# mLSTM stage of a fused four-layer kernel: masked queries at half width, score products in row groups, row normalisation on ScalarE

## The diff under test

- A second mask `blk4` is made from `blk`: its two halves added, 128 partitions x 4. A partition is now marked in one of 4 columns, which partitions 0 to 63 and 64 to 127 use for different heads. `qx` shrinks from 8 to 4 copies of 128 columns for each chunk.
- `scores` takes 64 partitions at a time (row group g): for each chunk, group and sequence one product of 64 x 64 weights with 4 x 64 columns. Group g writes bank `ps_q[g]`, chunk c its half of it.
- `weights` reads bank g, so that its heads are 4 of each chunk; it waits for both exponentials ahead of the first product. `exps` waits for the products of the tile two back at once.
- The row normalisation goes from VectorE to ScalarE: an activation with Identity, with the same scale and bias for each row, behind take(t+2) in the body and ahead of the loop for the first three tiles.
- EPS is added with a tensor_tensor from a tile `eps_t`, made by a memset on VectorE ahead of the loop.

```
+        blk4 = st.sb("blk4", [P, HC // 2])
...
+                    c.link(nc.gpsimd.tensor_tensor(blk4[:], blk[:, 0:HC // 2], blk[:, HC // 2:], ALU.add))
...
-            qx = [sm.sb(f"qx{u}", [P, DC, HC, P]) for u in range(2)]
+            HH, ROWS = HC // 2, P // 2
+            qx = [sm.sb(f"qx{u}", [P, DC, HH, P]) for u in range(2)]
+            eps_t = sm.sb("eps_t", [P, HN])
...
-                            nc.gpsimd.tensor_tensor(qx[u][:, c], tl.xc[k % 4][:, c:c + 1, :].to_broadcast([P, HC, P]),
-                                                    blk[:].rearrange("p (h o) -> p h o", o=1).to_broadcast([P, HC, P]), ALU.mult).then_inc(qx_ready, 1)
+                            nc.gpsimd.tensor_tensor(qx[u][:, c], tl.xc[k % 4][:, c:c + 1, :].to_broadcast([P, HH, P]),
+                                                    blk4[:].rearrange("p (h o) -> p h o", o=1).to_broadcast([P, HH, P]), ALU.mult).then_inc(qx_ready, 1)
...
                     def scores(r, k):
                         t, u = 4 * r + k, k % 2
                         for c in range(DC):
-                            at(pe, qx_ready, 2 * t + c + 1)
-                            at(pe, c_ready, 2 * t + c + 3)
-                            for b in range(2):
-                                half = slice(S * b, S * (b + 1))
-                                ins = nc.tensor.matmul(ps_q[c][half, :], tl.xc[k % 4][:, DC + c, half], qx[u][:, c, :, half], start=True, stop=True)
+                            at(pe, qx_ready, 2 * t + c + 1, alone=True)
+                            for g in range(2):
+                                if c == 0:
+                                    at(pe, c_ready, 2 * t + g + 3, alone=True)
+                                rows = slice(ROWS * g, ROWS * (g + 1))
+                                for b in range(2):
+                                    half = slice(S * b, S * (b + 1))
+                                    ins = nc.tensor.matmul(ps_q[g][half, c * HH * S:(c + 1) * HH * S], tl.xc[k % 4][rows, DC + c, half],
+                                                           qx[u][rows, c, :, half], start=True, stop=True, skip_group_check=True)
                         ins.then_inc(qk_done, 1)
...
+                    def norm(r, k):
+                        t = 4 * r + k
+                        at(act, tl.turned, t + 1)
+                        nc.scalar.activation(tl.xn[k % 2][:], flat(env.x[:, bass.ds(t, 1), :]), ACT.Identity, bias=env.nmr[:, bass.ds(t, 1)],
+                                             scale=env.rstd[:, bass.ds(t, 1)]).then_inc(tl.xn_ready, 1)
...
                         for c in range(DC):
-                            at(act, c_ready, 2 * t + c + 1)
+                            at(act, c_ready, 2 * t + 2)
                             nc.scalar.activation(e_sb[u][:, c, :], ps_e[c][:], ACT.Exp).then_inc(e_ready, 1)
...
                             tl.take(act, r, k + 2)
+                        if not isinstance(t, int) or t + 3 < NT:
+                            norm(r, k + 3)
                         if not isinstance(t, int) or t + 1 < NT:
                             exps(r, k + 1)
...
+                    norm(0, 0)
+                    norm(0, 1)
                     tl.take(act, 0, 0)
+                    norm(0, 2)
                     tl.take(act, 0, 1)
...
-                        for ch in range(DC):
-                            at(vec, e_ready, 2 * t + ch + 3)
-                            nc.vector.tensor_tensor(flat(c_sb[u][:, ch * HC:(ch + 1) * HC, :]), ps_q[ch][:], e_sb[u][:, ch, :], ALU.mult).then_inc(c_ready, 1)
+                        at(vec, e_ready, 2 * t + 4)
+                        for g in range(2):
+                            nc.vector.tensor_tensor(c_sb[u][:].rearrange("p (c g j) s -> p g c (j s)", c=DC, g=2)[:, g],
+                                                    ps_q[g][:].rearrange("p (c n) -> p c n", c=DC),
+                                                    e_sb[u][:].rearrange("p c (g n) -> p g c n", g=2)[:, g], ALU.mult).then_inc(c_ready, 1)
...
-                        c.link(nc.vector.tensor_scalar(nrm[:], nrm[:], EPS, None, ALU.add))
+                        c.link(nc.vector.tensor_tensor(nrm[:], nrm[:], eps_t[:], ALU.add))
...
-                        if not isinstance(t, int) or t + 3 < NT:
-                            tl.norm(vec, c, r, k + 3)
                         if not isinstance(t, int) or t + 1 < NT:
                             weights(r, k + 1)
...
-                    for k in range(3):
-                        tl.norm(vec, c, 0, k)
+                    c.link(nc.vector.memset(eps_t[:], EPS))
                     weights(0, 0)
```

## The computation

```
D  = exp(log_D - max_log_D)                       # causal gates, per head, 64 x 64
qk = einsum('bhsd,bhtd->bhst', qh, kh) / sqrt(dh)
C  = qk * D
normalizer = max(abs(C.sum(-1)), exp(-max_log_D))
h  = einsum('bhst,bhtd->bhsd', C / (normalizer + EPS), vh)
hn = (h - mean(h)) * rsqrt(var(h) + EPS) * ln_scale
```

## Where the time went without the edit

| | |
|---|---|
| median of 3 runs | 3515.44 us (3513.55 to 3516.16) |
| the profiled execution | 3512.57 us, its span 3510.8 us |
| busy in the whole span | TensorE 81%, VectorE 55%, ScalarE 40%, GpSimd 26% |
| l1m in the span | from about 1169 to 1402 us |
| mean granted TensorE clock | 0.906 of full speed |

### Profiler output for the unedited kernel

One profiled execution on the slowest core, in us unless ns is written; L12 is line 12 of the kernel. 1 busy time (PEld: TensorE's weight loads), 2 busy tenths in 40 slices (PEclk: granted clock), 3 DMA queues, 4 the chain that ended last, 5 costly groups with the idle time before them and its releaser, 6 DMA issues. The chain is left out here.

```text
span 3510.8 us, 65234 instructions
## 1 busy us (share of the span) xinstructions
PE 2844.3 (81%) x20739; PEld 1979.0 (56%) x20771; DVE 1937.1 (55%) x3917; ACT 1417.3 (40%) x3151; POOL 922.1 (26%) x866
## 2 busy tenths in 40 slices
PE   1999999996878476389967666967647999999998
PEld 0344444444766233366645556857526888888886
DVE  7899999992652577631166541164554344444333
ACT  0677777775223233233323324513322333333332
POOL 3122222100010565230121051074231322223322
PEclk9999999998999788589987578988878999999999
DMA  6133333313301100311122013432123222222222
GB/s 190 37 106 105 106 106 101 100 52 129 77 15 38 30 21 12 111 48 55 63 75 81 1 79 118 139 96 59 48 97 102 70 69 74 70 73 71 73 75 65
DMA packets 255162, 266.53 MB, mean 76 GB/s; under 512 B 51011, under 2 KB 207328, under 8 KB 254966
## 3 DMA queue, kind: packets, MB, share of 16 engines
q1 hardware_dynamic: 245750, 238.84, 22.7%
q0 software_dynamic: 9216, 25.12, 2.1%
HBM read 184.69 MB, written 83.76 MB: 76 GB/s over the span
## 5 line engine op out<-in xcount | busy, mean ns | idle before, releaser
L683 DVE TENSOR_REDUCE l0a_mx<-l0a_ps_a 128x4 f32<-128x1024 f32 x512 | 597.0, 1217 | 57.1 <-PE l0a_ps_a L559 50.7
L648 ACT ACTIVATE l0a_pr<-l0a_ps_e 128x512 f32<-128x512 f32 x1024 | 534.2, 600 | 115.6 <-PE l0a_ps_e L570 115.4
L3578 POOL TENSOR_TENSOR x_res<-x_res,l3f_wb 128x512 f32<-128x512 f32 x192 | 249.2, 1298 | 652.1 <-ACT x_res L3541 572.8
L3627 DVE TENSOR_TENSOR x_res<-x_res,l3f_ps_u 128x512 f32<-128x512 f32 x192 | 132.2, 688 | 367.8 <-POOL x_res L3578 367.5
L570 PE MATMUL l0a_ps_e<-l0a_q,l0a_k 128*128 128x256 bf16 x2048 | 324.5, 277 | 4.9 <-ACT l0a_pr L648 4.9
L3444 PE MATMUL l3f_ps_g<-l3f_xt,l3e_gate 128*128 128x512 f32 x1152 | 303.8, 399 | 0.0
L3547 ACT ACTIVATE l3f_hh<-x_res 128x512 fp32r<-128x512 f32 x192 | 121.4, 632 | 442.7 <-DVE x_res L3627 442.7
L3444 PE MATMUL l3f_ps_u<-l3f_xt,l3e_up 128*128 128x512 f32 x1152 | 293.7, 390 | 0.0
L586 PE MATMUL l0a_ps_m<-l0a_pr,l0a_v 128*20 128x256 f32 x4096 | 272.4, 384 | 0.1
L570 PEld LDWEIGHTS l0a_ps_e<-l0a_q,l0a_k 128*128 128x128 bf16 x2048 | 146.2, 97 | 196.4 <-ACT l0a_pr L648 129.4
L3472 PE MATMUL l3f_ps_y<-l3f_hh,l3e_down 128*128 128x512 f32 x768 | 238.2, 391 | 16.5 <-DVE l3f_hl L3633 16.5
(11 more groups left out here) (540 smaller groups left out, 5156.3 us busy)
## 6 DMA issues: line engine op xcount, KB each, us to landing
l3f_wb<-l_token_weights SPq DMA_DIRECT2D x128, 192.0 KB, 2.8
l3f_wb<-l_token_weights SPq DMA_DIRECT2D x128, 128.0 KB, 3.0
l0a_q<-l0a_qs SPq DMA_DIRECT2D x128, 96.0 KB
l0a_k<-l0a_ks SPq DMA_DIRECT2D x128, 96.0 KB
slots_in<-zero SPq DMA_DIRECT2D x1, 10240.0 KB, 33.0
l2e_xi<-slots_in SPq DMA_DIRECT2D x80, 128.0 KB, 2.1
slots_out<-l2e_yo SPq DMA_DIRECT2D x80, 128.0 KB, 1.7
l3f_wb<-l_token_weights SPq DMA_DIRECT2D x128, 64.0 KB, 2.6
```

Of the source, the lines that this page charges most:

```text
L648: nc.scalar.activation(pr[(i % 2) * G + g][:], ps_e[n % EB][:], ACT.Exp).then_inc(e_done, 1)
L683: nc.vector.tensor_reduce(mx[t % 2][:, :, 2 * gp:2 * gp + 2, i].rearrange("p c g -> p g c"), ps_a[gp][:], AX.X, ALU.max).then_inc(a_free, 1)
L3578: nc.gpsimd.tensor_tensor(h(n), h(n), wb[n % 2][:], ALU.mult).then_inc(m_done, 1)
L3627: nc.vector.tensor_tensor(h(n), h(n), ps_u[n % 2][:], ALU.mult).then_inc(h_done, 1)
```

## Timing with the edit

The kernel now needs 1.6% less time.

The changed kernel takes 3456.8 us (median of 4 runs, 3453.64 to 3461.12) against 3515.65: ratio 0.9837, 95% interval 0.9825 to 0.9849. The forecast was 3462.

What follows compares the result with a forecast made beforehand. VectorE was taken to bound the mLSTM stage: 28 tiles in 146.1 us instead of 198.06 save 52.0; tail 1.4, head 1.7, low clock -2 make 53.1. From 3515.44 that gives 3462 us, range 3453 to 3482.

Steps and rivals of the forecast that it cites:

- VectorE as the bound, before and after: mLSTM stage: VectorE sets the tile, busy 40.52 of 50 us before; afterwards it would still be named its own releaser.
- The plain tile: Tile without a hardware-loop turn, product to product: 4.68 + 0.33 + 0.03 us, against 7.05 before.
- the gap: VectorE's pause between last reduction and next product: 0.33 us (0.29 to 0.45), 1.07 us at a loop turn.
- Prices: Instruction times: normalisation on ScalarE 0.62 us, each half-width query 1.04, EPS step 0.17 plus 0.03 held, scores about 1.1.
- Head and tail: Stage's start and end: first query pair 1.7 us sooner; last EPS step 0.17 instead of 1.60 us, worth 1.4 once.
- Low clock: Tiles at TensorE's lower clock level, where its loop takes 4.7 to 5.7 us: 2 us charged in all.
- Masked queries: GpSimd's queries at half width, 1.04 us each instead of 1.886: off the path, by itself worth nothing in steady state.
- First rival: ScalarE and TensorE's loop takes over at 4.88 us, 5.25 with loop turns; some 3471 us, chance 0.12.
- EPS rival: VectorE's EPS step still waits for GpSimd's queries, 0.5 us back in 21 tiles: 11 us, 3473; chance 0.10.
- Row groups: TensorE's scores in two groups side by side: 1.94 us to about 1.1, worth nothing at full clock.
- the second rival: Row groups run one after the other: 15 us given back at the lower clock level, 3475; chance 0.08.
- Table loads: Slower rival: Identity outside ScalarE's Exp and Copy table set, two 1.283 us loads a tile, 3533 us; chance 0.04.

## Afterwards

### Why the prediction was right, and where it was off

- **VectorE as the bound, before and after**: right. It names itself as releaser in all 28 tiles after the change and in 26 before; the other two name the scores, at the end of stretches of 6.8 us at the lower clock (0.50), and come no later than others (gaps of 0.42 and 0.41 us). ScalarE with 0.5 us more work changes nothing; VectorE with 1.03 us less moves the bound to the scores.
- **The plain tile**: 5.04 predicted, 4.97 measured. The term off is the gap, taken as 0.33 and measured at 0.23; at the loop turn 1.07 against 0.77. The rest of the tile came to 4.74 with the EPS step, against 4.71. So 28 tiles came out shorter by 21 x 0.07 + 7 x 0.23 = 3.1 us (4.97 against 5.04, 5.52 against 5.75; measured 146.1 - 143.3 = 2.8). The prediction took the new gap to be one of the two old ones; the trace had no plain tile without a normalisation, and the ends of 0.29 and 0.45 did not hold the gap.
- **Prices**: normalisation 0.62 predicted, 0.59 measured (the Trainium skill, "ScalarE: Activation LUTs", section "Rules for kernel authors", would have kept this step on VectorE; the run with the normalisation alone, 38.5 us shorter, decides against it here). Queries 1.04, measured 1.04. EPS held 0.03, measured 0.06. Scores about 1.1: 1.09 outside the hardware loop (at 1328.09), 1.32 inside it, where two of the sixteen matmuls start at once and the next two 0.24 us later, while outside it four start at once; why they start late there was not tried.
- **Head and tail**: 1.7 and 1.4 predicted, 13.94 - 11.69 = 2.25 and 6.05 - 4.63 = 1.42 measured. The head's term is the one of the two that was mis-sized: it counted the first pair of queries, and 1.64 us came ahead of the first product, but another 0.61 came between the first and the second.
- **Low clock**: 2 us charged, none lost; the granted clock over the 28 tiles was 1.00. With the 2.8 us of the tiles and 0.55 of the head, these 2 us make up the 5.3 us by which the stage (58.4 saved) did better than the sum (53.1). All three erred to the same side.
- **Masked queries**, "by itself this is worth nothing there": wrong, though it did not enter the sum. Half width and row groups alone saved 25.8 us, because the normalisation left on VectorE is held by one GpSimd instruction, and that was half as long (0.81 against 1.76 us). The prediction's own reading of the earlier trace rows had this mechanism.
- **First rival**: its sum was wrong. I added whole instructions that overlap, and got 5.25 us; the run without centring shows the loop at about 4.24 us or less. It had more margin than the 0.12 suggested.
- **EPS rival**: its mechanism is right, its condition was not met. The new form waits as the old one does; half-width queries end 0.2 us after the step starts (1256.58 against 1256.38).
- **Row groups** ran beside each other, so the second rival falls: the same columns took 1.94 us in the earlier trace rows. "Worth nothing at full clock" fits what was run: with the normalisation alone the old scores set no tile at full clock, at tiles of 5.17 us, and three at the lower one, for 1.14 + 1.01 + 0.77 = 2.9 us in all. Leaving the row groups alone out of the change, with its tiles of 4.97 us, was not tried.
- **Table loads**: none in the stage, so the slower rival falls.
- **What no part of the prediction had**: the centring is the next step that GpSimd can hold. It did not decide here, since the queries end before it; at full width it costs 0.14 us a tile on average.

### What to carry to other kernels

Find which engine sets the tile, then look among its instructions for one whose length varies: its excess is a wait that no releaser row shows. An engine that is off the path, as GpSimd is here, can still set the time through the instructions it holds up, so shortening its single instruction can be worth as much as taking work off the bound. Before filling an idle slot of another engine, check which tile the work after that slot belongs to.

### What the runs showed that was not expected

- VectorE is held by GpSimd until the running instruction ends, not until its queue is empty: the normalisation of the earlier trace rows, which came 0.3 us into two queries of 1.9 us, ended with the first (1.76 us). In the run with the normalisation alone an EPS step that came 1.8 us in, just before the first query ended, was not held at all (0.17 us, with the second query running), and one that came 2.4 us in was held for 1.2 us. Held steps ended 0.03 to 0.3 us after the instruction. The wait shows as a longer step; no wait row names GpSimd.
- Not every VectorE step is held. Beside running queries, steps that read PSUM and one SBUF tile keep their 0.17 us, and the mean, a reduction of one SBUF tile, keeps its 0.42 us even with the queries issued twice.
- It goes both ways: GpSimd's keep takes 0.92 us where VectorE's square has just begun, and 0.73 us once the square is on ScalarE.
- The granted clock rose with the denser stage: 0.94 in the earlier trace rows, 1.00 in the same window after. Over the 28 tiles it was 0.91 before, 0.92 with half width and row groups alone, 0.97 with the normalisation alone, 0.96 with queries twice and 1.00 in the changed kernel, so neither part alone brought it to full clock. What in the shorter tiles does it stays open.
